# The places of SBUF tiles in a gated graph network: matmul operands from multiples of 2048 bytes on, small tiles behind them

## The chip, the core and the metric

One NeuronCore of a Trainium2 chip runs the whole program. The time is the device time of one launch in microseconds (us), the median of several executions.

## What is computed

The input x is 8 graphs of 1024 nodes with 256 features each (f32); `adj` is one 1024 x 1024 matrix, used both as in-matrix and as out-matrix. Three gated steps are made for each graph, then a residual and a layer norm:

```python
h = x
for _ in range(3):
    a_in  = einsum('nm,bmd->bnd', adj, h)
    a_out = einsum('nm,bmd->bnd', adj, h)
    av = concatenate([a_in, a_out], -1)
    z  = sigmoid(av @ w3.T + w3_b + h @ u3.T + u3_b)
    r  = sigmoid(av @ w4.T + w4_b + h @ u3.T + u3_b)
    hv = tanh(av @ w5.T + w5_b + (r * h) @ u5.T + u5_b)
    h  = (1 - z) * h + z * hv
out = layernorm(x + h)
```

## The kernel before

Since in- and out-matrix are the same, the two halves of each of w3, w4 and w5 are added once at the start, and every product is then one of 256 x 256. To keep precision at the speed of the `float32r` type, every matmul operand is split into a rounded part (`_hi`) and the rest (`_lo`), and each product is three matmuls: hi*hi, lo*hi and hi*lo (`product`, line 389 of the profile). Each has a 128 x 128 stationary operand (512 bytes a partition) and a moving operand of 128 x 512 (2048 bytes a partition).

The work is 24 turns (8 graphs by 3 steps), two graphs interleaved. A turn has two parts on TensorE, in this order:

- A, the aggregation: for each of two chunks of 512 nodes and two feature tiles, 8 node tiles by 3 matmuls, so 96. Moving: `adjT_hi`, `adjT_lo`. Stationary: `hnat_hi`, `hnat_lo`, slices of 512 bytes one behind the other.
- the products S (with u3), R (w4), Z (w3) and V (w5, then u5), 12 matmuls each and chunk, so 120. Moving: `agg_hi/lo`, `mov_hi/lo` of the chunk. Stationary: the weight tiles `u3T_hi` and so on.

In the first turn A is cut into halves of 256 moving columns (`half_A`, line 410), which read two runs of 128 columns: with h = 0 those that begin 0 and 1024 bytes into the operand's slice of 2048, with h = 1 those that begin 512 and 1536 bytes into it. Each half-chunk is 48 such matmuls; the order is chunk 0 h 0 (in two pieces), chunk 1 h 0, chunk 0 h 1, chunk 1 h 1. Between them stand transposes of `adj` and of the weights (lines 426 and 436). While TensorE multiplies, ScalarE rounds the hi parts and applies sigmoid and tanh, VectorE makes the lo parts, the gate arithmetic and 32 x 32 transposes, and SyncE's queue moves the blocks that turn h from features to nodes. Semaphores order the engines; nothing of that order depends on where a tile lies.

`sb` hands out SBUF in the order of the calls. The first free byte of a partition is 16512. `ident` (512 bytes) stands there, and every later tile begins behind all earlier ones. From the declared sizes the starts follow:

| tiles | start, modulo 2048 | modulo 512 | role |
|---|---|---|---|
| adjT_hi, adjT_lo | 640 | 128 | moving, A |
| hnat_hi, hnat_lo | 1280 | 256 | stationary, A |
| agg_hi/lo, mov_hi/lo | 1728 | 192 | moving, products |
| the ten weight tiles | 640 | 128 | stationary, products |

The slices inside a tile are whole multiples of 2048 bytes apart for moving operands and of 512 bytes for stationary ones, so the remainders hold for each slice. All starts are multiples of 64.

```python
for a in tiles:
    todo = [(s, m) for k, (m_hi, m_lo) in enumerate(moving)
            for s, m in ((stationary(0, k, a), m_hi), (stationary(1, k, a), m_hi),
                         (stationary(0, k, a), m_lo))]
```

Of the kernel before, what the change touches and what calls it, by code (L numbers as in the profile page):

```python
# [44 lines left out]
F32R = mybir.dt.float32r  # L45
# [3 lines left out]
P = 128  # L49
STEPS = 3  # L50
EPS = 1e-5
DMA = 16
EXCHANGE = 16 * DMA


def gnn_program(nc, x, adj, w3_w, w3_b, u3_w, u3_b, w4_w, w4_b, w5_w, w5_b, u5_w, u5_b, out):
    B, N, D = x.shape
    Q, SQ = 4, 32
    KT = N // P
    DT = D // P  # L60
    CH = 512
# [7 lines left out]
    with ExitStack() as ctx:  # L69
        def sb(name, shape, dt=F32):  # L70
            return ctx.enter_context(nc.sbuf_tensor(name, shape, dt))
# [2 lines left out]
            return ctx.enter_context(nc.semaphore(name))  # L74


        ident = sb("ident", [P, P])
        adjT_hi = sb("adjT_hi", [P, KT, N], F32R)
        adjT_lo = sb("adjT_lo", [P, KT, N], F32R)
        W = ("u3", "w4", "w3", "w5", "u5")  # L80
        w_hi = {w: sb(f"{w}T_hi", [P, DT, D], F32R) for w in W}
        w_lo = {w: sb(f"{w}T_lo", [P, DT, D], F32R) for w in W}
        bias_row = sb("bias_row", [5 * DT, P])
        bias_in = sb("bias_in", [P, 5, DT])
        bias = sb("bias", [P, 3, DT])
        minus_half = sb("minus_half", [P, KT])

        hT = [sb(f"hT{i}", [P, Q, DT, N // Q]) for i in range(2)]

        hnat_hi = sb("hnat_hi", [P, KT, D], F32R)  # L90
        hnat_lo = sb("hnat_lo", [P, KT, D], F32R)

        blocks = sb("blocks", [P, Q, DT * KT * SQ])
        h_nodes = sb("h_nodes", [P, Q, DT, KT, SQ])

        x_in = sb("x_in", [P, KT, D])
        x_res = sb("x_res", [P, KT, D])
        stats = sb("stats", [P, KT, 6])
        mean2 = sb("mean2", [P, KT])
        minus_mean = sb("minus_mean", [P, KT])  # L100
# [3 lines left out]
        sum_sq = sb("sum_sq", [P, KT])  # L104
        var_eps = sb("var_eps", [P, KT])
        rstd = sb("rstd", [P, KT])

        agg_hi = [sb(f"agg_hi{c}", [P, DT, CH], F32R) for c in range(2)]
        agg_lo = [sb(f"agg_lo{c}", [P, DT, CH], F32R) for c in range(2)]
        mov_hi = [sb(f"mov_hi{c}", [P, DT, CH], F32R) for c in range(2)]  # L110
        mov_lo = [sb(f"mov_lo{c}", [P, DT, CH], F32R) for c in range(2)]
        zbuf = [sb(f"zbuf{c}", [P, DT, CH]) for c in range(2)]
        rbuf = [sb(f"rbuf{c}", [P, DT, CH]) for c in range(2)]

        slot = [ctx.enter_context(nc.psum_tensor(f"slot{i}", [P, DT, CH], F32)) for i in range(4)]

# [89 lines left out]
        def features(t, a):  # L206

            return t[:, :, a * P:(a + 1) * P].rearrange("p k (i d) -> p k i d", i=Q)

        def exchanged(a):  # L210

            return h_nodes[:, :, a, :, :].rearrange("p i k d -> p k i d")
# [347 lines left out]
        def _(act):  # L560
            def copy(dst, src):
                return nc.scalar.activation(dst, src, ACT.Copy)  # L562
# [30 lines left out]
            def turn(p, pos, first=False, last=False):  # L593
# [13 lines left out]
                def nodes_hi(a):  # L607

                    if a == 0:
# [3 lines left out]
                        else:  # L613
                            act.wait_ge(s_prep, EXCHANGE * (g + 2))
                    copy(features(hnat_hi, a), features(x_in, a) if fresh else exchanged(a)).then_inc(s_nat_hi, 1)
# [57 lines left out]
        def _(dve):  # L673
# [26 lines left out]
            def blocks_of_h(i, g, done):  # L700

                for c in range(CHUNKS):
                    dve.wait_ge(s_h, nth(g, c))
                    nc.vector.transpose(by_blocks(blocks[:, 2 * c:2 * c + 2, :].rearrange("p r n -> p (r n)")),
                                        by_blocks(hT[i][:, 2 * c:2 * c + 2, :, :].rearrange("p r a n -> p (r a n)"))
                                        ).then_inc(done, 1)
# [62 lines left out]
            def residual(n, t):  # L769

                dve.wait_ge(s_fin, EXCHANGE * (n + 1))
                for a in range(DT):
# [25 lines left out]
            def turn(p, pos, first=False, last=False):  # L798
# [6 lines left out]
                if final or not fresh:  # L805

                    dve.wait_ge(s_prep, EXCHANGE * (g + 1))
                    blocks_of_h(1 - i, g - 1, s_fblocks if final else s_blocks)

                for c in range(CHUNKS):  # L810
                    if pos in (0, 1):
                        dve.wait_ge(s_prep, EXCHANGE * (g + 1))
                    else:
# [32 lines left out]
                for c in range(CHUNKS):  # L846
# [3 lines left out]
                    if fresh and prepare:  # L850

                        if c == 0 and final:
                            dve.wait_ge(s_fin, EXCHANGE * (n + 1))
                        elif c == 0:
                            dve.wait_ge(s_prep, EXCHANGE * (g + 1))
                        if c == 0:
# [57 lines left out]
```

## Time and profile before

| | |
|---|---|
| three runs | 1235.00, 1235.01, 1235.89 us; median 1235.01 |
| span of the profiled execution | 1234.2 us |
| TensorE matmul | busy 1216.2 us, 5421 matmuls |
| TensorE weight load | busy 995.0 us |
| VectorE, ScalarE, GpSimd busy | 743.2, 425.9, 29.0 us |
| mean granted TensorE clock | 0.996 |

The span runs from the first to the last instruction of the profiled execution. No other time of that execution is given; its span is 0.8 us below the median of the runs, which also hold what lies before the first and behind the last instruction. A matmul's duration in the profile overlaps with the next one's, so the rate of the engine is read from the distance between starts.

### The profile page before, as it was taken

The page shows a single profiled execution, that of the slowest core. Times are in us where ns is not written, and L with a number is a line of the kernel's source. Part 1 is how long each engine was busy: PE and PEld are TensorE (multiplying, and loading weights), DVE is VectorE, ACT ScalarE, POOL GpSimd, SP SyncE. Part 2 cuts the span into 40 slices and gives each one's busy share as a digit, 9 for nine tenths or more (in the row PEclk, how much of TensorE's full clock was granted, in tenths as well). Part 3 has the DMA queues.
Part 4 walks back from the last instruction along what each step waited for, and adds up shares of the span by engine and source line. Part 5 has one row for each costly group of instructions (what it writes and reads, how often), then busy time and mean ns, then how long its engine had stood idle before and what let it go on. Part 6 is the DMA issues. An engine that isn't in the chain of part 4 may idle for free.

```text
span 1234.2 us, 13559 instructions
## 1 busy us (share of the span) xinstructions
PE 1216.2 (99%) x5421; PEld 995.0 (81%) x5421; DVE 743.2 (60%) x786; ACT 425.9 (35%) x566; POOL 29.0 (2%) x30
## 2 busy tenths in 40 slices
PE   8999999999999999999999999999999999999995
PEld 8888888888888888888888888888888888888884
DVE  5655474575774735646759365474685754735666
ACT  4414234143342431422425324134153341332424
POOL 1000000000100000000001000000010100000000
PEclk9999999999999999999999999999999999999998
DMA  8220110101414001011232310100123411001012
GB/s 292 71 82 1 35 26 9 35 3 50 143 46 137 18 18 35 1 35 30 64 111 70 103 35 1 35 24 11 35 77 111 121 33 35 15 20 35 1 35 68
DMA packets 51609, 64.86 MB, mean 53 GB/s; under 512 B 8790, under 2 KB 33888, under 8 KB 51552
## 3 DMA queue, kind: packets, MB, share of 16 engines
q1 hardware_dynamic: 51392, 64.00, 18.5%
q8 instruction: 48, 0.79, 0.3%
q14 instruction: 9, 0.07, 0.0%
q0 software_dynamic: 160, 0.01, 0.0%
HBM read 23.07 MB, written 8.39 MB: 25 GB/s over the span
## 4 chain that ended last, share of the span: by engine, by line
PE 97%; DVE 1%; DMA 1%; ACT 0%; issue 0%; SPq 0%; POOL 0%; ACTq 0%; POOLq 0%; DVEq 0%
PE slot L389 95%; PE slot L410 2%; DMA rbuf<-in_adj_dram 1%; PE slot L426 0%; DVE stats L777 0%; DVE x_in L766 0%; PE slot L436 0%; DVE rbuf L755 0%; SPq L265 0%; DVE hnat_lo L675 0%; DVE rbuf L751 0%; ACT adjT_hi L562 0%; POOL rstd L366 0%; ACT hnat_hi L562 0%; DVE zbuf L757 0%
## 5 line engine op out<-in xcount | busy, mean ns | idle before, releaser
L389 PE MATMUL slot<-adjT_hi,hnat_hi 128*128 128x512 f32 x736 | 290.9, 395 | 0.0
L389 PE MATMUL slot<-adjT_hi,hnat_lo 128*128 128x512 f32 x736 | 290.7, 395 | 0.0
L389 PE MATMUL slot<-adjT_lo,hnat_hi 128*128 128x512 f32 x736 | 290.6, 395 | 0.0
L562 ACT ACTIVATE agg_hi<-slot 128x1024 fp32r<-128x1024 f32 x48 | 49.3, 1027 | 448.3 <-PE slot L389 439.0
L675 DVE TENSOR_TENSOR agg_lo<-slot,agg_hi 128x1024 fp32r<-128x1024 f32 x48 | 58.8, 1225 | 202.3 <-ACT agg_hi L562 202.3
L389 PEld LDWEIGHTS slot<-adjT_hi,hnat_hi 128*128 128x128 f32 x736 | 138.2, 188 | 33.8 <-issue 0.7
L389 PEld LDWEIGHTS slot<-adjT_lo,hnat_hi 128*128 128x128 f32 x736 | 138.2, 188 | 33.5
L389 PEld LDWEIGHTS slot<-adjT_hi,hnat_lo 128*128 128x128 f32 x736 | 138.2, 188 | 33.4
L849 DVE TENSOR_TENSOR rbuf<-slot,zbuf 128x1024 f32<-128x1024 f32 x48 | 58.8, 1225 | 109.9 <-PE slot L389 103.1
L639 ACT ACTIVATE rbuf<-rbuf,bias 128x512 f32<-128x512 f32 x96 | 64.2, 716 | 117.6 <-DVE rbuf L849 117.6
L625 ACT ACTIVATE rbuf<-slot,bias 128x512 f32<-128x512 f32 x96 | 61.1, 686 | 110.8 <-PE slot L389 110.8
L860 DVE TENSOR_TENSOR rbuf<-rbuf,hT 128x1024 f32<-128x1024 f32 x48 | 58.8, 1226 | 50.4 <-ACT rbuf L639 50.4
L389 PE MATMUL slot<-mov_hi,u5T_hi 128*128 128x512 f32 x192 | 75.7, 394 | 0.0
L389 PE MATMUL slot<-mov_hi,u3T_hi 128*128 128x512 f32 x192 | 75.7, 394 | 0.0
L389 PE MATMUL slot<-agg_hi,w4T_hi 128*128 128x512 f32 x192 | 75.6, 394 | 0.0
L389 PE MATMUL slot<-agg_hi,w3T_hi 128*128 128x512 f32 x192 | 75.6, 394 | 0.0
L389 PE MATMUL slot<-agg_hi,w5T_hi 128*128 128x512 f32 x192 | 75.6, 394 | 0.0
L389 PE MATMUL slot<-mov_lo,u5T_hi 128*128 128x512 f32 x192 | 75.4, 393 | 0.0
L389 PE MATMUL slot<-mov_lo,u3T_hi 128*128 128x512 f32 x192 | 75.2, 392 | 0.0
L389 PE MATMUL slot<-agg_lo,w4T_hi 128*128 128x512 f32 x192 | 75.2, 392 | 0.0
L389 PE MATMUL slot<-agg_lo,w3T_hi 128*128 128x512 f32 x192 | 75.2, 392 | 0.0
L389 PE MATMUL slot<-agg_lo,w5T_hi 128*128 128x512 f32 x192 | 75.2, 392 | 0.0
(107 smaller groups left out, 1914.5 us busy)
## 6 DMA issues: line engine op xcount, KB each, us to landing
h_nodes<-blocks SPq DMA_DIRECT2D x368, 64.0 KB, 2.0
hT<-blocks SPq DMA_DIRECT2D x128, 64.0 KB, 2.0
x_in<-in_x_dram SPq DMA_DIRECT2D x7, 1024.0 KB, 5.5
x_res<-in_x_dram SPq DMA_DIRECT2D x7, 1024.0 KB, 6.3
out_dram<-x_res SPq DMA_DIRECT2D x7, 1024.0 KB, 4.4
zbuf<-in_adj_dram SPq DMA_DIRECT2D x2, 512.0 KB, 3.9
rbuf<-in_adj_dram SPq DMA_DIRECT2D x2, 512.0 KB, 7.4
x_in<-in_x_dram SPq DMA_DIRECT2D x2, 512.0 KB, 9.0
```

Of the source, the lines that this page charges most:

```text
L389: last = nc.tensor.matmul(ps[:, a, :], s, m, start=opens and n == 0, stop=closes and n == len(todo) - 1)
L410: last = nc.tensor.matmul(cols(slot[c][:, a, :]), stat[:, k, a * P:(a + 1) * P], cols(mov[:, k, c * CH:(c + 1) * CH]), start=(k == 0 and n ...
L562: return nc.scalar.activation(dst, src, ACT.Copy)
L625: return nc.scalar.activation(rbuf[c][:, a, :], slot[c][:, a, :], ACT.Tanh, bias=bias[:, 2, a:a + 1])
L639: r = nc.scalar.activation(rbuf[c][:, a, :], rbuf[c][:, a, :], ACT.Sigmoid, bias=bias[:, 1, a:a + 1])
L675: return nc.vector.tensor_tensor(dst, src, hi.bitcast(F32), ALU.subtract)
L849: nc.vector.tensor_tensor(rbuf[c][:], slot[3 - c][:], zbuf[c][:], ALU.add).then_inc(s_r_sum, 1)
L860: nc.vector.tensor_tensor(like_h(rbuf[c]), like_h(rbuf[c]), chunk(i, c), ALU.mult).then_inc(s_rh, 1)
```

## The change

A tile `first_home` that nothing uses fills the bytes 16512 to 18432, and the order of the `sb` calls is changed: `adjT`, the weights, `hnat`, `agg` and `mov` come first, then the large tiles that no matmul of a turn reads, and all small ones stand last. Every one of the operand tiles has a size that is a multiple of 2048, so each now begins at a multiple of 2048: all four remainders of the table above become 0. The large tiles of the other engines (`hT`, `blocks`, `h_nodes`, `x_in`, `x_res`, `zbuf`, `rbuf`) begin at multiples of 2048 too, and `ident` with them. The last byte in use goes from 218816 to 220736.

No instruction is added, taken away or moved on any engine: each engine's list of instructions, operands and waits is the same as before but for the addresses (and the line numbers).

```diff
--- before.py
+++ after.py
@@ -51,6 +51,7 @@
 EPS = 1e-5
 DMA = 16
 EXCHANGE = 16 * DMA
+FIRST, HOME = 16512, 18432
 
 
 def gnn_program(nc, x, adj, w3_w, w3_b, u3_w, u3_b, w4_w, w4_b, w5_w, w5_b, u5_w, u5_b, out):
@@ -74,27 +75,32 @@
             return ctx.enter_context(nc.semaphore(name))
 
 
-        ident = sb("ident", [P, P])
+        first_home = sb("first_home", [P, HOME // 4 - FIRST // 4])
         adjT_hi = sb("adjT_hi", [P, KT, N], F32R)
         adjT_lo = sb("adjT_lo", [P, KT, N], F32R)
         W = ("u3", "w4", "w3", "w5", "u5")
         w_hi = {w: sb(f"{w}T_hi", [P, DT, D], F32R) for w in W}
         w_lo = {w: sb(f"{w}T_lo", [P, DT, D], F32R) for w in W}
+        hnat_hi = sb("hnat_hi", [P, KT, D], F32R)
+        hnat_lo = sb("hnat_lo", [P, KT, D], F32R)
+        agg_hi = [sb(f"agg_hi{c}", [P, DT, CH], F32R) for c in range(2)]
+        agg_lo = [sb(f"agg_lo{c}", [P, DT, CH], F32R) for c in range(2)]
+        mov_hi = [sb(f"mov_hi{c}", [P, DT, CH], F32R) for c in range(2)]
+        mov_lo = [sb(f"mov_lo{c}", [P, DT, CH], F32R) for c in range(2)]
+
+        hT = [sb(f"hT{i}", [P, Q, DT, N // Q]) for i in range(2)]
+        blocks = sb("blocks", [P, Q, DT * KT * SQ])
+        h_nodes = sb("h_nodes", [P, Q, DT, KT, SQ])
+        x_in = sb("x_in", [P, KT, D])
+        x_res = sb("x_res", [P, KT, D])
+        zbuf = [sb(f"zbuf{c}", [P, DT, CH]) for c in range(2)]
+        rbuf = [sb(f"rbuf{c}", [P, DT, CH]) for c in range(2)]
+
+        ident = sb("ident", [P, P])
         bias_row = sb("bias_row", [5 * DT, P])
         bias_in = sb("bias_in", [P, 5, DT])
         bias = sb("bias", [P, 3, DT])
         minus_half = sb("minus_half", [P, KT])
-
-        hT = [sb(f"hT{i}", [P, Q, DT, N // Q]) for i in range(2)]
-
-        hnat_hi = sb("hnat_hi", [P, KT, D], F32R)
-        hnat_lo = sb("hnat_lo", [P, KT, D], F32R)
-
-        blocks = sb("blocks", [P, Q, DT * KT * SQ])
-        h_nodes = sb("h_nodes", [P, Q, DT, KT, SQ])
-
-        x_in = sb("x_in", [P, KT, D])
-        x_res = sb("x_res", [P, KT, D])
         stats = sb("stats", [P, KT, 6])
         mean2 = sb("mean2", [P, KT])
         minus_mean = sb("minus_mean", [P, KT])
@@ -104,13 +110,6 @@
         sum_sq = sb("sum_sq", [P, KT])
         var_eps = sb("var_eps", [P, KT])
         rstd = sb("rstd", [P, KT])
-
-        agg_hi = [sb(f"agg_hi{c}", [P, DT, CH], F32R) for c in range(2)]
-        agg_lo = [sb(f"agg_lo{c}", [P, DT, CH], F32R) for c in range(2)]
-        mov_hi = [sb(f"mov_hi{c}", [P, DT, CH], F32R) for c in range(2)]
-        mov_lo = [sb(f"mov_lo{c}", [P, DT, CH], F32R) for c in range(2)]
-        zbuf = [sb(f"zbuf{c}", [P, DT, CH]) for c in range(2)]
-        rbuf = [sb(f"rbuf{c}", [P, DT, CH]) for c in range(2)]
 
         slot = [ctx.enter_context(nc.psum_tensor(f"slot{i}", [P, DT, CH], F32)) for i in range(4)]
```

## Rows read from the trace of the kernel before

**Rows 1.** The page: span, TensorE's busy time, and its granted clock in 40 slices.
```profile
span 1234.2 us, 13559 instructions
...
PE 1216.2 (99%) x5421; PEld 995.0 (81%) x5421; DVE 743.2 (60%) x786; ACT 425.9 (35%) x566; POOL 29.0 (2%) x30
...
PEclk9999999999999999999999999999999999999998
```

**Rows 2.** The page: the chain that ended last, by engine and by line.
```profile
PE 97%; DVE 1%; DMA 1%; ACT 0%; issue 0%; SPq 0%; POOL 0%; ACTq 0%; POOLq 0%; DVEq 0%
PE slot L389 95%; PE slot L410 2%; DMA rbuf<-in_adj_dram 1%; PE slot L426 0%; DVE stats L777 0%; DVE x_in L766 0%; PE slot L436 0%; DVE rbuf L755 0%; SPq L265 0%; DVE hnat_lo L675 0%; DVE rbuf L751 0%; ACT adjT_hi L562 0%; POOL rstd L366 0%; ACT hnat_hi L562 0%; DVE zbuf L757 0%
```

**Rows 3.** The same chain in time: start us, us, what.
```profile
23.48 5.70 PE slot L410 x48
29.18 1.75 PE slot L436 x16
30.93 5.69 PE slot L410 x48
...
37.36 5.70 PE slot L410 x48
43.06 625.92 PE slot L389 x2712
669.00 546.09 PE slot L389 x2364
1215.09 0.67 PE slot L551 x6
```

**Rows 4.** What TensorE waited for: us in total, times, longest us.
```profile
PE slot L551 <- DVE zbuf L757: 3.5, 2, 2.1
PE slot L426 <- DMA rbuf<-in_adj_dram: 1.9, 1, 1.9
PE slot L419 <- POOL ident L357: 1.5, 1, 1.5
```

**Rows 5.** TensorE's groups by form: busy us, mean ns of one, idle before.
```profile
L389 PE MATMUL slot<-adjT_hi,hnat_hi 128*128 128x512 f32 x736 | 290.9, 395 | 0.0
...
L389 PE MATMUL slot<-mov_hi,u5T_hi 128*128 128x512 f32 x192 | 75.7, 394 | 0.0
...
L389 PE MATMUL slot<-agg_lo,w4T_hi 128*128 128x512 f32 x192 | 75.2, 392 | 0.0
...
L389 PE MATMUL slot<-agg_hi,w4T_lo 128*128 128x512 f32 x192 | 74.5, 388 | 0.0
...
L410 PE MATMUL slot<-adjT_hi,hnat_hi 128*128 128x256 f32 x64 | 18.4, 288 | 0.2 <-DVE hnat_lo L675 0.2
```

**Rows 6.** Timeline, TensorE, start of the aggregation of a turn: start us, us.
```profile
319.67 0.39 PE L389 MATMUL slot<-adjT_hi,hnat_hi 128*128 128x512 f32 x1
319.90 0.40 PE L389 MATMUL slot<-adjT_hi,hnat_lo 128*128 128x512 f32 x1
320.14 0.39 PE L389 MATMUL slot<-adjT_lo,hnat_hi 128*128 128x512 f32 x1
320.37 0.40 PE L389 MATMUL slot<-adjT_hi,hnat_hi 128*128 128x512 f32 x1
```

**Rows 7.** Timeline, TensorE: first product of that turn, first matmul of the next.
```profile
342.06 0.40 PE L389 MATMUL slot<-mov_hi,u3T_hi 128*128 128x512 f32 x1
342.30 0.40 PE L389 MATMUL slot<-mov_hi,u3T_lo 128*128 128x512 f32 x1
...
369.55 0.46 PE L389 MATMUL slot<-adjT_hi,hnat_hi 128*128 128x512 f32 x1
```

**Rows 8.** Busy time of the engines in that turn's aggregation and products.
```profile
319.67:342.07 22.40, 22.40 (x98) 18.02 (x97) 12.05 (x12) 6.26 (x11) 1.19 (x2) 1.00 0.48 139
342.07:369.50 27.43, 27.43 (x121) 22.35 (x119) 23.53 (x34) 13.61 (x17) 2.21 (x1) 1.00 0.17 42
```
(Columns: window and its length in us, then PE, PEld, DVE, ACT and POOL busy with their instructions, granted clock, share of the DMA engines, GB/s.)

## The prediction

> **What bounds the kernel now.** The page comes first. TensorE multiplies for 99% of the span at a granted clock that is full in every slice but the last [rows 1], and the chain that ended last is 97% TensorE, 95% of it on line 389 [rows 2]. The waits come next, to see whether anything is still late for TensorE: there are 6.9 us in all, before the first transposes, for the first rows of adj and in the last transposes [rows 4]. The groups of line 389 have no idle time at all [rows 5]. So from 43.06 us to 1215.09 us nothing but the rate of TensorE counts: 5076 matmuls in 625.92 + 546.09 = 1172.0 us [rows 3], which is 230.9 ns from start to start. (Line 389 has 3 x 736 + 15 x 192 = 5088; the last 12 lie behind the point where the chain changes engine.)
>
> The timeline and the windows then show that this rate is not one number. The aggregation of a turn begins at 319.67 us [rows 6] and its products at 342.06 us [rows 7]: 22.39 us for 96 matmuls, 233.2 ns each. The products take until 369.55 us, where the next aggregation begins [rows 7]: 27.49 us for 120, 229.1 ns each. Both kinds stream 512 columns at a granted clock of 1.00, the level of 2.4 GHz [rows 8], at which 512 columns would take 213.3 ns if one went in a cycle. That is an estimate; no row shows it. What differs is which tiles are read. VectorE and ScalarE don't explain it: they are busy 12.1 and 6.3 us of the slower 22.4 us, and 23.5 and 13.6 us of the faster 27.4 us [rows 8].
>
> Inside the products there is a third rate. A matmul's modelled duration is its spacing and a constant: 395 ns in the aggregation less 233.2 is 162. By that constant the groups with 394, 392 and 388 ns [rows 5] have spacings of 232, 230 and 226 ns; those at 226 have a low part of a weight as stationary operand, and their successor begins early.
>
> **The change part by part.** (1) The instructions: none is added, removed or moved, so counts, waits and queues give 0. (2) The filler and the order of the small tiles: no instruction reads the filler, 0. (3) The start addresses of what TensorE reads. This is the whole question, and its cost is not in the trace: no row shows a kernel with other addresses. The nearest rows bound it.
>
> First, which property of an address could cost? With tiles starting at 640 or 1728 modulo 2048, each moving slice of 2048 bytes runs over one multiple of 2048. If that crossing were what costs, aggregation and products would pay the same, since both cross once. The first turn tests it more sharply: with h = 0 one of the two runs (from 1664 on) crosses, with h = 1 (1152 and 2176) none does, and the half-chunks take 5.70 us with h = 0 and 5.69 and 5.70 us with h = 1 [rows 3]. So the crossing is worth under 0.01 us in 48 matmuls, and I expect nothing from its removal. What is left is the distance between what streams as moving operand and what is loaded as the next stationary operand: 128 against 256 modulo 512 in the aggregation, 192 against 128 in the products. The change makes it 0 in both.
>
> Bounds for a start-to-start time after the change. Below: the lowest group, 226 ns, for all: (230.9 - 226) x 5088 = 24.9 us saved. The lower estimate of 213.3 ns would save 17.6 x 5088 = 89.5 us. Above: the halves of the first turn take 5.70 us for 48 matmuls of 256 columns [rows 3], 118.75 ns, and so 237.5 ns for 512 columns: (237.5 - 230.9) x 5088 = 33.6 us lost.
>
> The value I take: the aggregation, whose pair of tiles is the slower one, comes down to the rate of the products, and the products keep theirs. That is (233.2 - 229.1) x 2208 = 9.1 us. I choose it because the two rates are the only ones that the trace shows for whole parts, because the slower part has most to lose by a change of address, and because with equal remainders the two parts should then run alike. It is a choice between rates seen, not a mechanism proved.
>
> (4) The 192 half-width matmuls of the first turn take 4 x 5.7 = 22.8 us; at the same 1.8% they give 0.4 us, which I leave in the range. The transposes, 16 in 1.75 us [rows 3], are 109 ns each. (5) VectorE, ScalarE and the queue read and write at other addresses too. In the turns TensorE hides them: it never waits there. Ahead of 43 us and behind 1215 us they are on the chain, some 20 us together; a change of 1% in them would be 0.2 us. Taken as 0. If they lost their cover, a slower VectorE operation would show as a wait of TensorE in front of S or R; at 60% busy [rows 1] it has room.
>
> The sum: 1234.2 - 9.1 = 1225.1 us of span, and the 0.8 us between span and median on top, 1225.9; rounded, 1226 us.
>
> **Rivals.** *The rate doesn't move* (no gain from the addresses). Speaks for it: moving the columns read by 512 bytes changed nothing in the first turn. Against: two rates for one shape, clock and count of columns, with a lighter load beside the slower. It gives 1235.0 us. The Trainium skill, SBUF — State Buffer, section "Who interferes with whom", says that TensorE never waits on anyone in its reads of SBUF, by which the layout would be free. The trace agrees that no engine's activity slows it, but its two rates are not explained by that rule.
>
> *Equal remainders collide.* Moving stream and stationary load begin within a few ns of each other and now at the same offset in their 2048 bytes. If the excess comes from two reads of one part of the memory, the change makes it systematic. The place is each matmul of line 389. The products, at 229.1 ns, go to the 233.2 ns of the aggregation: 4.1 x 2880 = 11.8 us, so 1247 us; with the bound of 237.5 ns everywhere, 1269 us. It decides once the mean spacing is over 231.4 ns (0.5 ns x 5088 = 2.5 us). For it: the start of a load beside a stream is the one thing that every matmul has. Against it: the faster part is the one whose remainders are nearer (64 apart against 128). Nothing excludes it.
>
> *The excess goes nearly away.* If all of it comes from the odd starts, the spacing falls to between 226 and 213.3 ns: 1210 down to 1146 us. For it: 15 to 20 ns over the streaming time have no other owner in the trace. Against: all starts are multiples of 64 already, and neither h nor the slices' offsets of 512 leave a mark. The Trainium skill, TensorE: Matmul & The Clock Gate, section "Wait — 56ns, not 53.3ns?", gives start-to-start N / 2.4 GHz plus about 2.5 ns, 215.8 ns for 512 columns; an estimate by that page is 15.1 x 5088 = 76.8 us saved, 1158 us. No row here reaches that rate.
>
> **Chances and range.** Forecast, aggregation alone faster by 1 to 6 ns (1222 to 1232 us): 0.33. Nearly all of the excess gone or down to the lowest group (under 1215 us): 0.12. No move: 0.22. Slower: 0.33, of which 0.08 over 1250 us. The predicted time is that of the first, 1226 us. The range of 8 in 10 goes from 1205 us, which takes in the 226 ns case and leaves out some 0.1, to 1250 us; the forecast's own range is 1222 to 1232. Faster by over 0.2% (2.5 us, about what a measurement of this kernel can tell from no change) 0.45, within it 0.22, slower 0.33.
>
> **What would show it.** In the changed kernel's timeline the distance from the first adjT matmul of a turn to the first with mov_hi should be 22.0 us (22.39 before) and from there to the next aggregation 27.5 us. In the groups the three of the aggregation should drop from 395 ns to about 391, and the weights' stay between 388 and 394. TensorE's waits should stay under 7 us and the clock full. The prediction is wrong if the products' part moves by more than 0.1 us a turn, if both parts move together towards 216 ns, if the aggregation rises, or if TensorE waits somewhere inside the turns.

## The result, and the profile of the changed kernel

| | before | changed |
|---|---|---|
| median | 1235.01 us | 1214.22 us (1213.90 to 1214.53, 4 runs) |
| ratio | | 0.983, 95% interval 0.9818 to 0.9841 |
| span of the profiled execution (its own time) | 1234.2 us | 1212.7 us (1214.53 us) |

The change saves 20.8 us. The forecast was a saving of 9 us, to 1226 us: the sign was right, the size less than half of what was measured.

The page of the changed kernel: still one engine at full clock for 99% of the span.

```profile
span 1212.7 us, 13559 instructions
...
PE 1195.7 (99%) x5421; PEld 995.2 (82%) x5421; DVE 742.9 (61%) x786; ACT 425.3 (35%) x566; POOL 29.0 (2%) x30
...
PEclk9999999999999999999999999999999999999997
```

The number of instructions is the same, and VectorE, ScalarE and weight loads are busy as long as in [rows 1] to within 0.6 us. All that changed is how long TensorE takes. Its waits (us in total, times, longest) are the same three, and a small one of 0.2 us that was there before too:

```profile
PE slot L550 <- DVE zbuf L756: 3.5, 2, 2.1
PE slot L425 <- DMA rbuf<-in_adj_dram: 1.6, 1, 1.6
PE slot L418 <- POOL ident L356: 1.6, 1, 1.6
PE slot L409 <- DVE hnat_lo L674: 0.2, 1, 0.2
```

The chain that ended last, in time (start us, us, what). Lines are one lower than before, so 388 is the old 389 and 409 the old 410:

```profile
23.03 5.75 PE slot L409 x48
...
30.52 5.74 PE slot L409 x48
...
37.01 5.75 PE slot L409 x48
42.77 1139.97 PE slot L388 x5028
```

Against [rows 3]: 5028 matmuls in 1139.97 us are 226.7 ns from start to start, where it was 230.9. That is 4.17 ns x 5088 = 21.2 us of the 21.5 us by which the span fell; the other 0.3 us are there before the first full-width matmul, which starts that much earlier. The three half-chunks of the first turn, of 256 columns, went the other way, from 5.70 to 5.75 us.

The turn that [rows 6, 7] show of before, here in the timeline (start us, us); the aggregation begins at 314.63, the products at 336.39, the next aggregation at 363.59:

```profile
314.63 0.39 PE L388 MATMUL slot<-adjT_hi,hnat_hi 128*128 128x512 f32 x1
...
336.39 0.39 PE L388 MATMUL slot<-mov_hi,u3T_hi 128*128 128x512 f32 x1
...
363.59 0.44 PE L388 MATMUL slot<-adjT_hi,hnat_hi 128*128 128x512 f32 x1
```

The aggregation takes 21.76 us for 96 matmuls (22.39 before) and the products 27.20 us for 120 (27.49 before): 226.7 ns in both. The groups say it too (busy us, mean ns of one): 389 ns for each, where [rows 5] had 395, 394, 392 and 388.

```profile
L388 PE MATMUL slot<-adjT_hi,hnat_hi 128*128 128x512 f32 x736 | 286.5, 389 | 0.0
...
L388 PE MATMUL slot<-agg_lo,w4T_hi 128*128 128x512 f32 x192 | 74.7, 389 | 0.0
...
L388 PE MATMUL slot<-agg_hi,w4T_lo 128*128 128x512 f32 x192 | 74.7, 389 | 0.0
...
L409 PE MATMUL slot<-adjT_hi,hnat_hi 128*128 128x256 f32 x64 | 18.5, 289 | 0.2 <-DVE hnat_lo L674 0.2
```

The windows of the same two parts (length, then PE, PEld, DVE, ACT, POOL busy) against [rows 8]: the load beside TensorE is what it was.

```profile
314.63:336.39 21.76, 21.76 (x97) 18.02 (x96) 12.28 (x12) 6.35 (x11) 1.42 (x2) 1.00 0.49 143
336.39:363.59 27.20, 27.20 (x121) 22.39 (x120) 23.35 (x34) 13.61 (x17) 2.06 (x1) 1.00 0.17 43
```

### The profile page after: what moved, and what is told of

Same layout as the page of the kernel before. It is cut to its first block, busy times and chain, and to the rows that moved or that the text cites. A ratio compares the mean times of both kernels' runs of the same rounds, so it can differ in the third digit from the quotient of the medians.

```text
span 1212.7 us, 13559 instructions
## 1 busy us (share of the span) xinstructions
PE 1195.7 (99%) x5421; PEld 995.2 (82%) x5421; DVE 742.9 (61%) x786; ACT 425.3 (35%) x566; POOL 29.0 (2%) x30
## 4 chain that ended last, share of the span: by engine, by line
PE 96%; DVE 2%; DMA 1%; ACT 1%; issue 0%; POOL 0%; SPq 0%; ACTq 0%; POOLq 0%; DVEq 0%
PE slot L388 94%; PE slot L409 2%; DMA rbuf<-in_adj_dram 1%; PE slot L425 0%; DVE stats L776 0%; DVE rbuf L754 0%; DVE x_in L765 0%; DVE rbuf L750 0%; PE slot L435 0%; ACT adjT_hi L561 0%; DVE zbuf L756 0%; ACT rbuf L638 0%; DVE hnat_lo L674 0%; DVE rbuf L859 0%; DVE rbuf L848 0%
## 5 line engine op out<-in xcount | busy, mean ns | idle before, releaser
L388 PE MATMUL slot<-adjT_hi,hnat_hi 128*128 128x512 f32 x736 | 286.5, 389 | 0.0
L388 PE MATMUL slot<-adjT_lo,hnat_hi 128*128 128x512 f32 x736 | 286.3, 389 | 0.0
L388 PE MATMUL slot<-adjT_hi,hnat_lo 128*128 128x512 f32 x736 | 286.3, 389 | 0.0
L388 PE MATMUL slot<-mov_hi,u3T_lo 128*128 128x512 f32 x192 | 74.7, 389 | 0.0
L388 PE MATMUL slot<-mov_hi,u5T_lo 128*128 128x512 f32 x192 | 74.7, 389 | 0.0
L388 PE MATMUL slot<-agg_hi,w4T_lo 128*128 128x512 f32 x192 | 74.7, 389 | 0.0
```

The costliest lines, as they stand in the source:

```text
L388: last = nc.tensor.matmul(ps[:, a, :], s, m, start=opens and n == 0, stop=closes and n == len(todo) - 1)
```

## The experiments

What is open: is it the place of each operand by itself (a multiple of 256, 512 or 2048), the distance between the moving and the stationary one, the order of the tiles, or the crossing of a multiple of 2048? Since aggregation and products read different tiles, each kernel tests two pairs of starts. All use the order of the changed kernel, with fillers of other sizes, unless it is said otherwise; `pad_rest` and the like keep the other engines' tiles at multiples of 2048. "Spacing" below is the mean distance from a matmul's start to the next one's, over the whole run but for the few places where it is over 250 ns. "Distance" is the moving operand's start less the stationary one's, modulo 256. A figure from one run has no interval; where a kernel ran several times, its times lay within 1.7 us of each other.

**Old starts in the new order.**

```diff
-        first_home = sb("first_home", [P, HOME // 4 - FIRST // 4])
+        pad_adj = sb("pad_adj", [P, 512 // 4])       # ahead of adjT
...
+        pad_hnat = sb("pad_hnat", [P, 640 // 4])     # ahead of hnat
...
+        pad_agg = sb("pad_agg", [P, 448 // 4])       # ahead of agg
...
+        pad_rest = sb("pad_rest", [P, 320 // 4])     # ahead of hT
```

> The new order of the tiles, but each operand tile begins at its old remainder modulo 2048 (adjT and weights 640, hnat 1280, agg and mov 1728). If remainders alone decide, the two rates of before are back: 233.2 ns in the aggregation, 229.1 ns in the products, 1235 us. If the order or the region of the memory decides, the rate stays at 226.7 ns and the time at 1214 us.

Measured: 1235.32 us, ratio to before 1.000 (0.9991 to 1.001). The groups have their old durations back:

```profile
L390 PE MATMUL slot<-adjT_hi,hnat_hi 128*128 128x512 f32 x736 | 290.8, 395 | 0.0
...
L390 PE MATMUL slot<-agg_lo,w4T_hi 128*128 128x512 f32 x192 | 75.2, 392 | 0.0
L390 PE MATMUL slot<-agg_hi,w4T_lo 128*128 128x512 f32 x192 | 74.5, 388 | 0.0
```

The order of the tiles and their region do nothing; the remainders are the whole effect.

**Equal remainders that are not 0.** Here `pad_adj` 384, `pad_w` (ahead of the weights) 512, `pad_hnat` 1536, `pad_agg` 512 and `pad_rest` 1024 bytes.

> Equal remainders that are not 0: adjT and hnat begin at 512, agg, mov and the weights at 1024 modulo 2048. Every moving slice crosses one multiple of 2048 again. If the distance between moving and stationary operand decides (equal remainders are good), both parts stay at 226.7 ns, 1214 us. If the crossing or the absolute start modulo 2048 decides, both rise to about 229 to 233 ns, 1228 to 1240 us.

Measured, one run: 1213.50 us. Spacing 226.7 ns in both parts. The chain:

```profile
41.99 1139.72 PE slot L391 x5028
```

Every moving slice crosses a multiple of 2048 again and pays nothing. 2048 is not the number that counts.

**Moving operands alone at their old remainder.** `pad_w` 1920, `pad_agg` 192, `pad_rest` 1856 bytes.

> Only moving operands have their old remainders modulo 512: adjT begins at 128, agg and mov at 192, the stationary tiles at 0. If the moving start alone decides, the old rates are back, 233 and 229 ns, about 1235 us. If the stationary start alone decides, 226.7 ns and 1214 us. If the distance decides, something between or above, different from both, in each part.

**Stationary operands alone at their old remainder.** `pad_adj` 1920, `pad_w` 128, `pad_hnat` 128, `pad_agg` 1792 bytes.

> Only stationary operands have their old remainders modulo 512: hnat begins at 256, the weights at 128, the moving tiles at 0. If the stationary start alone decides, the old rates are back, about 1235 us. If the moving start alone decides, 226.7 ns in both parts and 1214 us. If the distance decides, both parts change, and not to the old pair of rates.

Measured, one run each: 1245.02 us with the moving tiles moved (spacing 232.3 ns in the aggregation, 233.2 in the products) and 1230.90 us with the stationary ones moved (226.8 and 232.4). Groups of the first, then of the second:

```profile
L389 PE MATMUL slot<-adjT_hi,hnat_hi 128*128 128x512 f32 x736 | 290.4, 395 | 0.0
...
L389 PE MATMUL slot<-agg_hi,w4T_hi 128*128 128x512 f32 x192 | 75.9, 396 | 0.0
```

```profile
L390 PE MATMUL slot<-adjT_hi,hnat_hi 128*128 128x512 f32 x736 | 286.3, 389 | 0.0
...
L390 PE MATMUL slot<-agg_lo,w4T_hi 128*128 128x512 f32 x192 | 75.9, 396 | 0.0
```

Neither side alone gives the old rates. The products pay 3 to 4 ns more than before when one of their tiles keeps its odd start and the other goes to a multiple of 2048: aligning half of a pair is worse than aligning none. That hnat at 256 costs nothing points to 256 as the period.

**Multiples of 256 in the old order.** Three small fillers in the kernel before:

```diff
+        pad_adj = sb("pad_adj", [P, 32])     # 128 bytes, behind ident
         adjT_hi = sb("adjT_hi", [P, KT, N], F32R)
...
+        pad_h = sb("pad_h", [P, 32])         # 128 bytes
         hT = [sb(f"hT{i}", [P, Q, DT, N // Q]) for i in range(2)]
...
+        pad_agg = sb("pad_agg", [P, 80])     # 320 bytes
         agg_hi = [sb(f"agg_hi{c}", [P, DT, CH], F32R) for c in range(2)]
```

> The order of the kernel before, with three fillers (128, 128 and 320 bytes) in it: adjT and the weights begin at 768, hnat at 1536, agg and mov at 256 modulo 2048, so all at multiples of 256 but not of 2048. If a multiple of 256 is enough, 226.7 ns in both parts and 1214 us. If 2048 (or 512) is needed, a part or both stay above 229 ns, 1225 to 1240 us. If the order matters, the same.

Measured: 1214.24 us, ratio 0.9826 (0.981 to 0.9842), spacing 226.7 ns in both parts. 576 bytes of filler in the old order give all that the change gives.

**Equal, but no multiples of 256.** `pad_w` 1984, `pad_hnat` 64, `pad_agg` 1984, `pad_rest` 1984 bytes.

> Equal remainders modulo 512 that are no multiples of 256: adjT and hnat at 128, agg, mov and weights at 64. If the distance between the two operands decides, both parts stay at 226.7 ns, 1214 us. If each start must by itself be a multiple of 256, both rise to 229 ns or more, above 1226 us.

Measured, one run: 1215.94 us, spacing 227.1 and 226.8 ns:

```profile
L390 PE MATMUL slot<-adjT_hi,hnat_hi 128*128 128x512 f32 x736 | 286.9, 390 | 0.0
...
L390 PE MATMUL slot<-agg_hi,w4T_hi 128*128 128x512 f32 x192 | 74.7, 389 | 0.0
```

This is the run that decides. With adjT at 128 (as before) the aggregation has the good rate, because hnat is at 128 too. No start needs to be a multiple of anything beyond 64; of the distances run, the good rate needs 0 modulo 256.

**A distance of 256, and one of 192.** `pad_adj` 128, `pad_w` 1856, `pad_hnat` 1984, `pad_agg` 256, `pad_rest` 1792 bytes.

> adjT at 256 with hnat at 0; agg and mov at 256 with the weights at 64. If multiples of 256 are enough whatever the distance, the aggregation stays at 226.7 ns and the products rise (weights at 64) to 230 ns or more, 1225 to 1235 us. If the distance modulo 512 decides, the aggregation rises as well, above 1240 us.

Measured, one run: 1234.11 us, 227.0 ns at 256 (as at 0) and 233.3 ns at 192.

**One operand at 64.** `pad_adj` 1920, `pad_hnat` 64, `pad_rest` 1984 bytes.

> adjT at 0 with hnat at 64; agg and mov at 64 with the weights at 0. By either theory both parts rise. If moving operands are what the start matters most for, the products rise more than the aggregation (the moving start cost 6.5 ns in the products and 5.6 in the aggregation when it alone was moved, the stationary start 5.7 ns in the products at 128): about 5 to 6 ns each, 1240 us.

Measured, one run: 1239.31 us, 233.3 ns in the aggregation (distance 192) and 230.5 in the products (64). The time was as expected, but its reasoning was not: the aggregation lost more (6.6 ns) than the products (3.8), and its rate is that of the other pair at 192. It goes by distance, not by which side is moved.

The 230.5 ns are a mean of two rates. Here are the first product of a turn and the first matmul of the next aggregation, for two turns that follow one another:

```profile
391.24 0.40 PE L389 MATMUL slot<-mov_hi,u3T_hi 128*128 128x512 f32 x1
...
418.73 0.39 PE L389 MATMUL slot<-adjT_hi,hnat_hi 128*128 128x512 f32 x1
...
441.13 0.40 PE L389 MATMUL slot<-mov_hi,u3T_hi 128*128 128x512 f32 x1
...
469.12 0.39 PE L389 MATMUL slot<-adjT_hi,hnat_hi 128*128 128x512 f32 x1
```

The 120 products of the first take 27.49 us (229.1 ns each), those of the second 27.99 us (233.3 ns), with the same matmuls on the same tiles. Of the 23 turns that another follows, 15 run at the first rate and 8 at the second. The half-width matmuls show the same: of three half-chunks of 48, one is clearly faster.

```profile
30.20 5.66 PE slot L410 x48
...
36.60 5.46 PE slot L410 x48
```

**Distances 32, 96, 160 and 224.** First `pad_adj` 1952, `pad_w` 2016, `pad_agg` 96, `pad_rest` 1952; then `pad_adj` 32, `pad_w` 1888, `pad_agg` 224, `pad_rest` 1824 bytes.

> Moving start minus stationary start, modulo 256: 32 in the aggregation (adjT at 32, hnat at 0), 96 in the products (agg and mov at 96, weights at 0). By the distance theory the rate at 32 lies between 226.7 ns (at 0) and 229 to 230.5 ns (at 64), and at 96 between those and 233 ns (at 128). A rival, that only whole multiples of 64 count, gives 226.7 ns at 32 and 229 to 230.5 ns at 96. Time 1218 to 1232 us.

> The distance modulo 256 is 160 in the aggregation and 224 in the products. By the distance theory 160 is at the high end, about 233 ns, and 224, near to a full 256, comes down towards 227 to 231 ns. If one of these two and the 32 and 96 of the run beside it goes under 226.7 ns, equal remainders are not the best layout.

Measured, one run each: 1247.34 and 1249.01 us. The chains, first of 32 and 96, then of 160 and 224:

```profile
22.71 5.61 PE slot L411 x48
...
42.02 1184.40 PE slot L390 x5076
```

```profile
22.17 5.64 PE slot L411 x48
...
41.56 1186.53 PE slot L390 x5076
```

Both expectations missed: nothing lies between. The spacing doesn't grow with the distance but jumps at the first step of 32 to 233.3 ns, and 224, also at 233.3, is only 1 ns better than 160 (234.3) where 227 to 231 was expected. And the half-width matmuls, which read the same adjT and hnat, are faster here (5.61 us for 48) than at distance 0 (5.75).

**The lo parts alone at 128.** The changed kernel with 128 bytes ahead of each of hnat_lo, agg_lo and mov_lo, and 1920 behind each pair:

```diff
+        pad_hnat_lo = sb("pad_hnat_lo", [P, 32])
         hnat_lo = sb("hnat_lo", [P, KT, D], F32R)
+        pad_agg = sb("pad_agg", [P, 480])
         agg_hi = [sb(f"agg_hi{c}", [P, DT, CH], F32R) for c in range(2)]
+        pad_agg_lo = sb("pad_agg_lo", [P, 32])
         agg_lo = [sb(f"agg_lo{c}", [P, DT, CH], F32R) for c in range(2)]
+        pad_mov = sb("pad_mov", [P, 480])
         mov_hi = [sb(f"mov_hi{c}", [P, DT, CH], F32R) for c in range(2)]
+        pad_mov_lo = sb("pad_mov_lo", [P, 32])
         mov_lo = [sb(f"mov_lo{c}", [P, DT, CH], F32R) for c in range(2)]
+        pad_hT = sb("pad_hT", [P, 480])
```

> The changed kernel with the lo parts alone at 128: hnat_lo, agg_lo and mov_lo begin at 128 modulo 256, all else at 0. If what collides is the moving stream of a matmul with the load of the next matmul's stationary operand, then in the aggregation the spacing behind the matmuls of adjT_hi with hnat_hi (which run while hnat_lo is loaded) is the long one, 231 ns or more, and those with hnat_lo stay at 227 ns. If a matmul's own two operands count, the one behind adjT_hi with hnat_lo is long instead. In the products, by either, the matmuls with agg_lo or mov_lo are long. One matmul in three is slower, so 1219 to 1228 us.

Measured, one run: 1230.76 us, above the range expected.

```profile
L394 PE MATMUL slot<-adjT_hi,hnat_lo 128*128 128x512 f32 x736 | 292.1, 397 | 0.0
L394 PE MATMUL slot<-adjT_hi,hnat_hi 128*128 128x512 f32 x736 | 291.4, 396 | 0.0
L394 PE MATMUL slot<-adjT_lo,hnat_hi 128*128 128x512 f32 x736 | 286.5, 389 | 0.0
...
L394 PE MATMUL slot<-agg_lo,w4T_hi 128*128 128x512 f32 x192 | 75.8, 395 | 0.0
L394 PE MATMUL slot<-agg_hi,w4T_lo 128*128 128x512 f32 x192 | 74.8, 389 | 0.0
L394 PE MATMUL slot<-agg_hi,w4T_hi 128*128 128x512 f32 x192 | 74.5, 388 | 0.0
```

In the aggregation two matmuls of three are slow: the one during which the displaced hnat_lo is loaded (396 ns, spacing 232.4) and the one that multiplies with it (397 ns, 234.0). In the products only the one that streams a displaced lo part is (395 ns, 234.1). Neither of the two theories fits alone. The rows can be read as both kinds of pair counting, the load beside a stream and a matmul's own two operands; that one late load puts off two matmuls would fit the aggregation as well, and no run tells the two apart.

**The products alone.** The old starts in the new order, and 64 bytes more ahead of the weights (`pad_w` 64, `pad_hnat` 576 for 640), so that the weights are at 704 and the distance in the products is 0:

> The old starts (adjT 640, hnat 1280, agg and mov 1728) in the new order, and only the weight tiles moved from 640 to 704, so that the distance is 0 modulo 256 in the products (192 and 192) and stays 128 in the aggregation. By the distance theory the products go from 229.0 to 226.7 ns and the aggregation stays at 233.2 ns: 2.3 ns x 2880 = 6.7 us faster than before, 1228.5 us, ratio 0.9946. By the step of the prediction that the products keep their rate: 1235 us.

Measured: 1227.90 us, ratio 0.9943 (0.9926 to 0.996). The groups:

```profile
L391 PE MATMUL slot<-adjT_hi,hnat_hi 128*128 128x512 f32 x736 | 290.5, 395 | 0.0
...
L391 PE MATMUL slot<-agg_hi,w4T_hi 128*128 128x512 f32 x192 | 74.7, 389 | 0.0
L391 PE MATMUL slot<-agg_hi,w4T_lo 128*128 128x512 f32 x192 | 74.7, 389 | 0.0
```

The products went to 227.0 ns, 2.0 ns x 2880 = 5.8 us. The aggregation, whose starts are the old ones, went from 233.2 to 232.3 ns, another 2.0 us that was not expected (where that comes from stands under *Still open*). The sum, 7.8 us, is within the interval of what was measured (7.45 us, 4.9 to 9.1).

All pairs of starts together, sorted by distance, spacing in ns:

| distance mod 256 | pairs (moving / stationary, modulo 512) | 512 columns | 48 matmuls of 256 columns (aggregation pairs only) |
|---|---|---|---|
| 0 | 0/0, 0/256, 256/0, 256/256, 128/128, 64/64, 192/192, and with 512 and 1024 modulo 2048 | 226.7 to 227.1 | 5.75 us |
| 32 | 32/0 | 233.3 | 5.61 us |
| 64 | 192/128; 64/0 | 229.0; 230.5 (229.0 and 233.3 by turns) | not run |
| 96 | 96/0 | 233.3 | not run |
| 128 | 128/256; 128/0; 0/128 | 233.2 and 232.3 (weights moved); 232.3; 232.4 | 5.70 us |
| 160 | 160/0 | 234.3 | 5.64 us |
| 192 | 0/64; 192/0; 256/64 | 233.3; 233.2; 233.3 | 5.66, 5.66 and 5.46 us |
| 224 | 224/0 | 233.3 | not run |

## Why the prediction was right in part and wrong in size

**The bound** was read rightly: the rate of line 389 and nothing else. Counts, waits, clock and the other engines' loads stayed. The 0.8 us between span and median cost accuracy: in the changed kernel the profiled execution's time is 1.8 us over its span (1214.53 and 1212.7), so the span of before stood about 1 us high against its median, and of the span's gain of 21.5 us 20.8 show in the median.

**The crossing of a multiple of 2048** was given no price from the two kinds of half-chunks. That held: at 512 and 1024 modulo 2048 each slice crosses and the time is 1213.50 us.

**The distance between moving and stationary operand** was named as what is left, and it is: equal remainders that are no multiples of 256 give the good rate, and every pair whose distance is not 0 modulo 256 is slower. That both parts would run alike was right as well, at 226.7 ns each.

**The value taken** is the step that failed: "the aggregation ... comes down to the rate of the products, and the products keep theirs". Two things were off in that one term. The aggregation fell by 6.5 ns and not 4.1, which makes 14.4 us in 2208 matmuls instead of 9.1. And the products did not keep 229.1 ns; they were off as well, at a distance of 64, and fell by 2.4 ns: 6.9 us in 2880 instead of 0. The sum is 21.3 us. The run that moves the weights alone shows the second part by itself (products to 227.0 ns, 1227.90 us). The products' rate was taken for a floor although their three groups of 394, 392 and 388 ns, under one shape and one clock, were a sign that they were disturbed too; the lowest of the three, 226 ns, came closer to the undisturbed rate. As the lower bound it gave 24.9 us and 1210 us, 4 us from the measurement, and the case it belongs to (under 1215 us) had 0.12 of the chance. That the lowest group lies so near is in part luck: it is the shortest member of a repeating pattern, and in the aggregation of before all three groups stand at 395 ns and tell nothing of the undisturbed rate.

**The half-width matmuls** of the first turn were put at a gain of 0.4 us that the sum left out. They cost some 0.05 us a half-chunk instead.

**The rivals.** *The rate doesn't move* is refuted by the ratio. The Trainium skill, SBUF — State Buffer, section "Who interferes with whom", has TensorE waiting on nobody in SBUF. Here no other engine slows it (226.7 ns with VectorE busy 12.28 of 21.76 us and with 23.35 of 27.20 us), but the rate of a stream of matmuls changes by up to 7.6 ns of 227 with the distance of its own two reads, so the measurement stands against reading that rule as freedom of layout. *Equal remainders collide* is refuted with 512 columns. With 256 its sign is there, though not its cause: distance 0 is the slowest seen, 5.75 us for 48 matmuls against 5.61 at 32 and 5.46 once at 192. *The excess goes nearly away* had its time (under 1215 us) come true at its upper end, but not its account: 226.7 ns is still 13.4 ns over the 213.3 estimated for 512 columns at 2.4 GHz, of 17.6 before. The Trainium skill, TensorE: Matmul & The Clock Gate, section "Wait — 56ns, not 53.3ns?", gives by its figure an estimate of 215.8 ns; no run here reached it.

**Still open** is the mechanism. That two reads of TensorE hinder one another fits every row with 512 columns, but it was not seen by itself, as each of these matmuls brings its own weight load; and with 256 columns distance 0 is the slow one. The rate is not a function of the distance alone either. The traces show why the same pair gives more than one rate: away from distance 0 the spacings fall into a pattern that repeats, and a pair can have two of them. In the timeline of before the modelled durations of the aggregation alternate, 0.39 and 0.40 us [rows 6]; the spacings in the trace are 229 and 238 ns in turn, mean 233.3. That holds for 20 of its 23 full-width aggregations. The other three repeat 232, 228, 230, 233, 241, 232 and 231 ns, mean 232.4, and so does every aggregation of the run that moved the weights alone. So the 2.0 us that came unexpected there are a change of pattern at the same starts, as are the 229.0 and 233.3 ns at 64. That what comes just before decides which pattern a stage falls into is likely (two of the three others in before begin behind a spacing of 295 and 332 ns), but not shown.

## What to carry to other kernels

When TensorE is the bound and has no idle time, divide a stage's time by its matmuls and compare stages of the same shape: two rates under one clock are a reason to look at addresses. Do not take the faster of the two for the floor: both can be disturbed, and groups of equal duration do not say that a stage is not. For pairs of 512 moving columns of float32r, let moving and stationary tiles start at the same remainder modulo 256; a few hundred bytes of filler do it, neither an order of the tiles nor a multiple of 2048 is needed, and moving only one of a pair can cost more than leaving both.

## What the runs showed of the hardware

- The spacing of 512-column float32r matmuls with a weight load each is 226.7 to 227.1 ns at distance 0 and 229 to 234.3 ns at the seven others that were run, with no order by size among those.
- At a distance other than 0 one pair of tiles can run at two rates within one execution: 229.0 and 233.3 ns at 64, 232.4 and 233.3 ns at 128.
- At distance 0 a matmul takes 5.75 us / 48 = 119.8 ns with 256 columns and 226.7 ns with 512. The difference, 106.9 ns for 256 columns, is close to one column a cycle at 2.4 GHz (106.7); by that estimate 13.1 and 13.4 ns are left over, the same for both widths.
- At 256 columns distance 0 is the slowest: 119.8 ns, against 118.7 at 128, 117.9 at 192 (113.8 in one half-chunk), 117.3 at 160 and 116.9 at 32. The best layout hangs on the width of the moving operand.
- The transposes, which stream 128 columns of f32, take 1.75 us for 16 in both kernels and in every other run, whatever the start of their tiles.
